# Gathering the rows of mixture-of-experts tokens two experts earlier, into the same four buffers

### Which function is being tuned?

```python
x = x + _L0_xattn_ref(_layernorm(x), ctx_512, ...)
x = x + _L0_attn_ref(_layernorm(x), ...)
x = x + _L0_ffn_ref(_layernorm(x), ...)
...
# _L0_ffn_ref: E, K, CAP, H, I = 64, 6, 128, 512, 192
scores = softmax(xf @ gate_w.T)
topk_w, topk_idx = top_k(scores, K)
...
gx = xp[buf_tok]                                  # (E, CAP, H): gather
g, u = split(einsum('ech,ehi->eci', gx, gate_up_proj), 2)
hid = silu(g) * u
eo = einsum('eci,eih->ech', hid, down_proj) * buf_w[..., None]
routed = zeros((T + 1, H)).at[buf_tok.reshape(-1)].add(eo.reshape(-1, H))[:T]
```

### What was edited?

A constant LEAD = 2 is added. Ahead of the loop GpSimd issues the gathers of experts 0 to 5 instead of 0 to 3; in step e of the loop it issues the gather of expert e + 6 instead of e + 4, and then the add of expert e as before. The number of buffers stays 4, and a gather still waits for the transpose of the expert four before it.

```diff
 G = 4
+LEAD = 2
...
-            for e in range(G):
+            for e in range(G + LEAD):
                 gather(e)
             pool.wait_ge(sums_stored[0], 32)
             for e in range(E - 1):
-                if e + G < E:
-                    gather(e + G)
+                if e + G + LEAD < E:
+                    gather(e + G + LEAD)
                 add(e)
```

### What does the profiler show before the change?

One profiled execution on the slowest core, in us unless ns is written; L12 is line 12 of the kernel. 1 busy time (PEld: TensorE's weight loads), 2 busy tenths in 40 slices (PEclk: granted clock), 3 DMA queues, 4 the chain that ended last, 5 costly groups with the idle time before them and its releaser, 6 DMA issues.

```text
span 879.8 us, 15776 instructions
## 1 busy us (share of the span) xinstructions
PE 815.2 (93%) x6176; PEld 572.4 (65%) x6176; DVE 392.1 (45%) x877; ACT 249.3 (28%) x462; POOL 256.4 (29%) x221
## 2 busy tenths in 40 slices
PE   5899999999999999999999999999899989988992
PEld 4666676676667676665644667776676767766760
DVE  2466473856647374652567622323222222222234
ACT  2336252442625254352213011121121112111210
POOL 2201212121111212100104424555445445444440
PEclk9999999999999999999999999999999999999997
DMA  9650000000000000210006059999999999999738
GB/s 341 250 205 13 13 2 1 14 1 13 3 13 1 1 14 1 91 37 13 1 12 253 11 201 371 308 307 303 299 296 303 292 292 292 301 298 291 198 64 278
DMA packets 46919, 131.88 MB, mean 150 GB/s; under 512 B 8690, under 2 KB 10226, under 8 KB 46864
## 3 DMA queue, kind: packets, MB, share of 16 engines
q1 hardware_dynamic: 32672, 106.16, 33.7%
q0 software_dynamic: 14192, 24.94, 13.3%
HBM read 114.53 MB, written 24.90 MB: 158 GB/s over the span
## 4 chain that ended last, share of the span: by engine, by line
PE 73%; DMA 16%; DVE 4%; issue 3%; ACT 2%; POOL 2%; SPq 0%; DVEq 0%; POOLq 0%; ACTq 0%
DMA arena<-x3n_rows,arena 11%; PE s_all L1113 11%; PE job_bank L940 8%; PE job_bank L1018 6%; PE job_bank L975 5%; PE job_bank L1023 4%; PE job_bank L1127 3%; PE job_bank L1126 3%; PE job_bank L916 3%; PE job_bank L911 3%; PE job_bank L1042 3%; DMA sums<-arena 3%; PE job_bank L921 2%; PE job_bank L983 2%; PE s_all L1067 2%
## 5 line engine op out<-in xcount | busy, mean ns | idle before, releaser
L1113 PE MATMUL s_all<-arena 128*128 128x128 f32 x1536 | 182.1, 275 | 0.4 <-ACT arena L604 0.4
L1113 PEld LDWEIGHTS s_all<-arena 128*128 128x128 f32 x1536 | 176.7, 192 | 1.1 <-issue 1.1
L503 POOL DMA_INDIRECT sums<-arena x63 | 99.9, 1586 | 152.5 <-DVE arena L835 122.6
L465 POOL TENSOR_TENSOR arena<-arena,rden 128x512 f32<-128x512 f32 (+1 forms) x40 | 38.3, 956 | 324.4 <-DVE rden L689 324.4
L825 DVE TENSOR_TENSOR arena<-arena,s_all 64x256 f32<-64x256 f32 x64 | 22.8, 356 | 202.5 <-ACT arena L614 202.5
L534 ACT COPY arena<-job_bank 128x512 f32<-128x512 f32 (+3 forms) x146 | 70.9, 502 | 88.5 <-PE job_bank L911 28.3
L604 ACT COPY arena<-job_bank 128x512 f32<-128x512 f32 x64 | 37.3, 585 | 163.8 <-PE job_bank L1099 163.8
L494 POOL DMA_INDIRECT arena<-x3n_rows,arena x64 | 67.3, 1051 | 43.8 <-issue 34.8
L643 DVE COPY arena<-job_bank 128x384 f32<-128x384 f32 (+4 forms) x120 | 67.8, 569 | 18.7 <-PE job_bank L1023 10.0
L1099 PEld LDWEIGHTS job_bank<-cst,arena 128*128 128x128 f32 x256 | 29.5, 140 | 63.6 <-DMA arena<-x3n_rows,arena 37.7
L940 PE MATMUL job_bank<-arena 128*128 128x512 f32 x160 | 70.6, 596 | 0.0
(11 more groups left out here) (126 smaller groups left out, 1068.8 us busy)
## 6 DMA issues: line engine op xcount, KB each, us to landing
arena<-experts_w SPq DMA_DIRECT2D x64, 640.0 KB, 7.0
arena<-experts_w SPq DMA_DIRECT2D x64, 512.0 KB, 6.0
arena<-mw SPq DMA_DIRECT2D x5, 960.0 KB, 15.6
arena<-woT SPq DMA_DIRECT2D x1, 2560.0 KB, 11.2
sums<-arena SPq DMA_DIRECT2D x8, 256.0 KB, 10.3
x3n_rows<-arena SPq DMA_DIRECT2D x8, 256.0 KB, 2.0
sums<-x_all SPq DMA_DIRECT2D x2, 1024.0 KB, 9.2
arena<-sums SPq DMA_DIRECT2D x2, 1024.0 KB, 6.6
```

What stands on the lines that cost most here:

```text
L503: nc.gpsimd.indirect_dma_start(sums[e % 2], bass.IndirectOffsetOnAxis(row_of[:, e:e + 1], 0), eo[:, e % G], None, bounds_check=TOK - 1, oo ...
L1113: last = mm(gu_bank[r % 2][:, m * P:(m + 1) * P], w[:, k, m], gxT[:, r % 2, k * P:(k + 1) * P], start=k == 0, stop=k == KD - 1)
```

### How long did it take before?

| | before |
|---|---|
| time, median of 3 runs | 885.48 us (883.54 to 888.22) |
| profiled execution: its time, its span | 881.62 us, 879.8 us |
| TensorE matmul busy | 815.2 us (93%) |
| VectorE, ScalarE, GpSimd busy | 392.1, 249.3, 256.4 us |
| chain that ended last | PE 73%, DMA 16%, of it 11% the gathers |
| gathers (L494), adds (L503) | 64 of 1051 ns, 63 of 1586 ns on GpSimd |
| gather, add: issue to landing, median | 6.5 us, 7.3 us |
| first and last transpose of experts' rows | 517.6 us, 843.9 us |

### Faster or slower?

Faster: a run takes 3.2% less time than it did.

| | before | after |
|---|---|---|
| time, median of 6 runs each | 885.39 us (877.29 to 888.22) | 855.92 us (854.03 to 857.93) |
| ratio, 95% interval | | 0.968 (0.964 to 0.972) |
| profiled execution: its time, its span | 881.62, 879.8 us | 856.76, 854.2 us |
| first to last transpose of experts' rows | 325.99 us | 300.81 us |
| PE waits for gathers | 21.2 us, 19 times | none |

The kernel is 3.2% faster, 29.5 us between the medians.

What follows compares the result with a forecast made beforehand. The prediction took TensorE in the experts' stage, held up by late gathers, as the bound: 885.5 - 21.2 = 864.3 us, with 2 us left for late weights or adds giving 866 us, range 861 to 877.

Steps and rivals of the forecast that it cites:

- the wait for gathers bounds the stage, and goes whole: Experts' stage: TensorE is held up by late gathered rows, 19 times, 21.2 us in all, and all of it goes.
- two experts of lead give 9.68 us: Each gather serves an expert two further on: 2 x 4.84 us more time, against a longest wait of 2.2 us.
- the two that the forecast named: Gather issued at 608.82 us: its buffer was said to have been free for about two experts by then.
- GpSimd's own order does not change its moments: GpSimd in the experts' stage keeps add, gather, add, gather at the same moments of TensorE's cycle; nothing removed or added.
- full DMA engines do not take the gain back: Transfers at 0.97 share, 305 GB/s, can go faster (356 GB/s seen); full engines would give 891 us; slower had chance 0.04.
- the 7% that were forecast: DMA engines in the experts' stage must move some 7% more per second at 4.84 us per expert.
- The lead of the weights: Expert weights are asked for about seven experts ahead, so a deficit in transfers would be paid from that lead.
- 21.2 us go: TensorE's listed waits for gathers in the experts' stage vanish: 885.5 - 21.2 = 864.3 us.
- 2 us of reserve: Left for weights or adds that become late, since adds already waited three times, 8.4 us; brings the forecast to 866 us.

### Why the direction was right and the size too small

The main cause is measured: before, GpSimd issued the gather of an expert only some 6 us before TensorE could use the rows, and the rows landed after a median of 6.5 to 6.8 us, up to 9.1 us. So 19 to 24 of the 64 gathers stopped TensorE in three profiles. Issued one or two experts earlier, into the same four buffers, none was late: the wait of 21.2 to 25.4 us went to zero, and the time from the first to the last transpose of experts' rows fell from 325.99, 328.92 and 333.18 us in three profiles to 300.81 us. Everything outside that stage took the same 555.6 to 556.2 us in all of them. The 6 us come from single cases: a gather issued at 608.82 us, the transpose before its own at 610.12, its own wanted 4.84 us later at 614.96, makes 6.1 us; where nothing had been late just before it was 5.8 us (568.18, and 569.15 + 4.84 = 573.99). Behind a transpose that started late a gather had more time: after the late one of 616.68 us it was issued 2.8 us before the next transpose (618.76 and 621.57), and not 1 us. So not every gather was late.

**That the wait for gathers bounds the stage, and goes whole: right.** The forecast said that two experts of lead give 9.68 us where 2.2 us were missing at most. A lead of a single expert, 4.84 us, already gave 855.58 us with no wait for a gather left. There was room for it: at 608.82 us the buffer had been free for 13.3 us, since the transposes of 595.09 to 595.53, nearer to three experts than to the two that the forecast named. Lead beyond the longest lateness is worth nothing.

**That GpSimd's own order does not change its moments: right, but for eight adds.** These waited up to 3.4 us for the add two before them. Else a gather is still issued right behind an add, at the same point of TensorE's cycle. In the changed kernel:

```profile
607.07 1.59 POOL L504 DMA_INDIRECT sums<-arena  x1 [1.90 <-DVE arena L836]
608.96 1.05 POOL L495 DMA_INDIRECT arena<-x3n_rows,arena  x1 [0.30 <-issue]
609.08 1.02 PE L1128 MATMUL job_bank<-arena 128*128 128x512 f32 x2
609.94 0.60 PE L1100 MATMUL job_bank<-cst,arena 128*128 128x128 f32 x4
```

The gather follows the add with 0.30 us between, 0.98 us before the next transpose; in the kernel before, the gather of 568.18 us was 0.97 us before it. Only the expert it serves is another. These rows also show how to read GpSimd here: 1.05 us is the writing of descriptors, the rows land 7.9 us (median) after the start. The Trainium skill, "Perfetto Trace Analysis", section "DMA Instruction — SWDGE (GPSIMD)", says that the profiler's end of such an instruction is the last descriptor and not the end of the transfer; by that rule, the trace agrees, 1.05 against 7.9 us.

**That full DMA engines do not take the gain back: right.** The share of busy time was 0.97 before and is 1.02 after in the same 40 us, yet 323 GB/s are moved instead of 305, 6% more, near the 7% that were forecast. The lead of the weights paid: their 640 KB loads take 12.0 us to land instead of 6.9, and TensorE waits for none. A share near 1 said that something was always in flight, not that no more could be moved.

**The step that failed is the size: "21.2 us go", taken from the median, less 2 us of reserve.** That gave 866 us; measured were 855.92. The late gathers of that same execution cost 26.8 us. The 10.1 us between forecast and result are 5.6 us of this unlisted loss, 2 us of reserve, and some 2.5 us for which the profiled execution was better than the median: it was 3.9 us shorter, but 1.6 us of that was a higher clock that the changed kernel did not get.

- The listed waits are not the whole price. In the same profiled execution the late gathers cost 26.8 us, not 21.2: from first to last transpose it took 325.99 us against 300.81, and in this profile the first gate and up product had run at the full clock, 1.62 us shorter than in the changed kernel. The intervals between transposes that end in a listed wait were 0.19 us longer, each, than the wait over the normal 4.84 us: 24.8 us in 19 intervals. Another 2.0 us lie in intervals with no listed matmul wait at all, of 4.9 to 5.1 us, many of them right behind a late one. The rows above show where it hides: the matmul at 609.08 us is listed to 610.10 us, but the next transpose starts at 609.94 when nothing is late. The wait is counted only from the listed end, 0.16 us too late. The Trainium skill, "Perfetto Trace Analysis", section "Tensor Engine Instruction (MATMUL, LD_WEIGHTS)", says that the end of a matmul in the profile is an estimate worked out from its size; by that rule, this case agrees. Three profiles give 1.21 to 1.26 us of time for each listed us.
- A wait of one execution was taken from the median of others. The profiled one took 881.62 us, the median was 885.4. Repeats of 884.92 and 889.34 us lost 28.1 and 30.7 us to late gathers, the second another 1.6 us to a stretch of lower clock. An execution's wait belongs to its own time: 881.62 - 26.8, and 1.6 us back for the clock, is 856.4 us, about half a microsecond from the result.
- The 2 us of reserve, for late adds and weights, bought nothing. Adds did wait longer, 20.3 us instead of 8.4, but TensorE shows no wait for it, and the gathers behind them have time to spare.

**Why the gathers were late at all.** With the late gathers kept and half of the weights' bytes left out, they landed after 5.2 us, the waits fell to 2.3 us and the time to 858.44 us. With full weights but adds that carry no rows, they landed after 4.1 us, with 0.2 us of waits, and the time was 852.33 us; here the gathers were also issued 0.5 us earlier, which changes the waits and not the landing. So the latency that the old lead just failed to cover is made by the other traffic, and both kinds have a part. The Trainium skill, "DMA: Bandwidth & Descriptors", section "SWDGE vs HWDGE vs iDMA", says that each DMA engine goes round its internal queues in turn, the software queue's and the hardware queue's among them; that weights on one queue slow gathers on the other, 6.5 to 6.8 us against 5.2, agrees with it. The adds' rows did more, with 11.7 MB fewer, than the weights with 33.1 MB fewer; how much of that is the add's place just ahead of the gather, no run here separates.

### What carries over to other kernels?

A buffer that is free long before its next load is issued is lead lying unused: look at what the issuing engine does between the two, here nothing but a program order that tied the gather to another expert's store. Compare the time from issue to landing with the time from issue to first use; where they lie within some tenths of each other, as 6.5 and about 6 us here, a few us more of lead remove the waits, and here much of the spread between runs with them (11 us before, 4 us after). For the size of the gain, take the distance from start to start of the repeated step against its undisturbed value, not the sum of listed waits, take out stretches of lower clock, and set it against the time of that same execution.

### What did the runs show of the hardware?

- DMA engines with a busy share of 0.97 at 305 GB/s (560 to 600 us) still moved 6% more when asked, 323 GB/s, and the price was latency: weights 6.9 to 12.0 us, gathers 6.6 to 7.9 us, adds 7.4 to 8.2 us.
- Taking 11.7 MB of accumulating stores out of 300 us brought the gathers' landing to 4.1 us; taking out 33.1 MB of weight loads brought it to 5.2 us. The queues' share of the engines' time fell from 98.4% to 82.5 and 81.6%.
- The granted TensorE clock from 515 to 530 us was 0.89 in the changed kernel, with one expert of lead and in both repeats of the kernel before, and 1.00 in the first profile of the kernel before and in the two runs with less traffic; it is worth 1.62 us on the first expert. It fell on the 24 matmuls behind the first transposes, 4.54 us instead of 2.92, and stood at 0.50 (1.2 GHz) from 519 to 522 us. In the repeat of 889.34 us it fell once more, at 812 us, on the 24 matmuls behind a wait of 2.10 us for a gather; behind a wait of 2.02 us at 789 us it did not. What decides it stays open.
